# Expert tiles' gate, up and way down in four groups of 32 columns, placed ahead of the weighted sums

### Which function is being tuned?

```python
xn = layernorm(x)                                   # x: 4 x 2048 x 256, f32
q, k, v = split(xn @ W_qkv.T + b_qkv)               # 16 heads of 16
scores = q @ k.T / 4 - slope[h] * |i - j|           # slope[h] = 2 ** (-h / 2)
s = (softmax(scores) @ v) @ W_out.T + b_out
# 8 experts in 2 groups; one group is kept, 2 experts of it per token, and one shared expert
routed = sum_e comb[t, e] * ((silu(xn @ w_gate[e]) * (xn @ w_up[e])) @ w_down[e])
shared = (silu(xn @ sw_gate) * (xn @ sw_up)) @ sw_down
out = x + s * silu(routed + shared)
```

### What does the change do?

Each product of gate and up, and each product of the way down, is issued as four matmuls, each with 32 of the 128 weight columns and its own 32 partitions of the result. The expert parts move behind the scores of all chunks of a step, and single-chunk steps take them at even steps instead of odd ones, so that they stand directly ahead of the weighted sums. The turn of a tile is placed likewise but stays whole.

```diff
         for part, apart in FF_APART:
             least = ff_first + i * FF_EACH if part == "turn" else 0
-            ready = next(st.chunks[0] for s, st in enumerate(STEPS) if (len(st.chunks) > 1 or s % 2 == 1) and st.chunks[0] >= ready + apart and ENDS[st.chunks[0]] >= least)
+            ready = next(st.chunks[0] for s, st in enumerate(STEPS) if (len(st.chunks) > 1 or s % 2 == 0) and st.chunks[0] >= ready + apart and ENDS[st.chunks[0]] >= least)
             FF_AT[i][part] = ready
...
                     for k, (c, wp, xp) in enumerate(PRODUCTS):
-                        mm = pe.matmul(F[:, n * TILE_IN:(n + 1) * TILE_IN], w_of(i, wp, c, n), xT[:, xp, c, :], start=(k == 0), stop=(k == len(PRODUCTS) - 1))
+                        for g in range(BPB):
+                            mine = slice(VW * g, VW * (g + 1))
+                            mm = pe.matmul(F[mine, n * TILE_IN:(n + 1) * TILE_IN], w_of(i, wp, c, n)[:, mine], xT[:, xp, c, :], start=(k == 0),
+                                           stop=(k == len(PRODUCTS) - 1), skip_group_check=True)
                     mm.then_inc(ff_gu, 1)
...
                     for t in range(2):
-                        mm = pe.matmul(F[:, t * D:(t + 1) * D], hid[:, t * P:(t + 1) * P], w[:, i % 3, WGU:WROW],
-                                       start=True, stop=True)
+                        for g in range(BPB):
+                            mm = pe.matmul(F[VW * g:VW * (g + 1), t * D:(t + 1) * D], hid[:, t * P + VW * g:t * P + VW * (g + 1)], w[:, i % 3, WGU:WROW],
+                                           start=True, stop=True, skip_group_check=True)
                     mm.then_inc(ff_down, 1)
...
                         if c in LIST_AT:
                             list_group(LIST_AT.index(c))
+                    for c in STEPS[s].chunks:
                         for i in ff_due("turn", c):
                             turn_tile(i)
                         for i in ff_due("gate", c):
```

### Where does the old version spend its time?

How to read it: one execution, slowest core, us unless ns; L and a number is a source line. 1 busy time by engine, 2 the same in 40 slices (tenths; PEclk the granted TensorE clock), 3 DMA queues, 4 the chain that set the end, 5 groups by cost and what they waited for, 6 DMA issues and landing times. The chain is left out here.

```text
span 1676.0 us, 39911 instructions
## 1 busy us (share of the span) xinstructions
PE 1545.5 (92%) x15352; PEld 678.9 (41%) x15352; DVE 1025.4 (61%) x2709; ACT 1369.7 (82%) x1734; POOL 495.6 (30%) x477
## 2 busy tenths in 40 slices
PE   5998997899989999999999999999999999998986
PEld 3555554223323343333444433334443343322365
DVE  7787875988854454445644544454445444577696
ACT  4787776888988889988889888998889889898821
POOL 1332331000013333333433333334333334122143
PEclk9999998999999999999999999999999999999999
DMA  6758776333343455544445554455554545377795
GB/s 201 261 194 261 246 214 190 88 113 90 90 134 111 131 159 144 140 130 127 136 124 137 152 135 130 131 135 146 133 134 131 133 131 137 103 233 222 218 321 189
DMA packets 197871, 265.28 MB, mean 158 GB/s; under 512 B 87968, under 2 KB 155088, under 8 KB 197424
## 3 DMA queue, kind: packets, MB, share of 16 engines
q1 hardware_dynamic: 165040, 171.44, 37.0%
q0 software_dynamic: 24192, 82.86, 16.3%
q10 hardware_dynamic: 8448, 8.39, 1.4%
HBM read 180.27 MB, written 90.46 MB: 162 GB/s over the span
## 5 line engine op out<-in xcount | busy, mean ns | idle before, releaser
L1457 ACT ACTIVATE probs_att<-SC_att 128x1024 f32<-128x1024 f32 (+10 forms) x1346 | 1126.5, 933 | 135.1 <-PE SC_att L1340 129.9
L1366 PE MATMUL O_att<-probs_att,V_att 128*32 128x512 f32 (+7 forms) x8160 | 666.5, 420 | 40.9 <-DVE probs_att L1484 21.2
L1484 DVE TENSOR_TENSOR probs_att<-probs_att,decay 128x128 f32<-128x128 f32 x1024 | 265.9, 286 | 270.9 <-ACT probs_att L1457 266.7
L1297 POOL DMA_INDIRECT ys<-ys_att,back_of_att x144 | 146.6, 1018 | 465.4 <-DVE ys_att L1548 349.2
L1366 PEld LDWEIGHTS O_att<-probs_att,V_att 128*32 128x32 f32 x8160 | 178.7, 109 | 212.6 <-issue 132.5
L1340 PE MATMUL SC_att<-Q,K_turned_att 64*128 64x512 f16 (+7 forms) x1268 | 223.3, 313 | 11.9 <-issue 5.4
L1340 PE MATMUL SC_att<-Q,K 64*128 64x512 f16 (+9 forms) x1181 | 204.6, 303 | 8.1 <-DVE K_turned_att L1471 7.9
L1340 PEld LDWEIGHTS SC_att<-Q,K_turned_att 64*128 64x128 f16 x1268 | 67.1, 94 | 253.4 <-ACT probs_att L1457 190.7
L1291 POOL DMA_INDIRECT x<-xn,row_of_att x144 | 138.9, 964 | 93.2 <-ACT probs_att L1457 72.6
L1285 POOL DMA_INDIRECT x<-w_rows,owner x72 | 73.5, 1022 | 276.7 <-DVE row_of_att L1531 217.9
L696 POOL TENSOR_TENSOR inverse<-qk_tok,inverse 128x512 f16<-128x512 f32 x64 | 75.3, 1184 | 175.9 <-ACT inverse L728 168.5
(11 more groups left out here) (201 smaller groups left out, 1660.3 us busy)
## 6 DMA issues: line engine op xcount, KB each, us to landing
K<-k_stack SPq DMA_DIRECT2D x86, 256.0 KB
Q<-q_stack SPq DMA_DIRECT2D x86, 256.0 KB
x<-ys POOLq DMA_DIRECT2D x32, 512.0 KB, 5.0
x<-in_x SPq DMA_DIRECT2D x24, 512.0 KB, 6.3
k_stack<-inverse SPq DMA_DIRECT2D x96, 128.0 KB
q_stack<-inverse SPq DMA_DIRECT2D x96, 128.0 KB
inverse<-k_stack SPq DMA_DIRECT2D x42, 256.0 KB
inverse<-q_stack SPq DMA_DIRECT2D x42, 256.0 KB
```

The source lines that it names most:

```text
L1297: nc.gpsimd.indirect_dma_start(keep["ys"], index(back_of[:, t, i:i + 1]), ys[:, i % 2, t, :], None).then_inc(ys_out[i % 2], 16)
L1366: mm = pe.matmul(O[VW * g:VW * (g + 1), col:col + width * len(mine)], V[par][:, k, :], spans[:, j0:j0 + BPB * (len(mine) - 1) + 1:BPB, :], ...
L1457: nc.scalar.activation(probs[home][:, side + chunk.base:side + chunk.base + chunk.width], SC[:, c % SLOTS, start:start + chunk.width], ACT ...
L1484: v.tensor_tensor(diag, diag, decay[:, head_of(chunk.head), :], ALU.mult).then_inc(faded, 1)
```

### How fast was the old version?

| | before |
|---|---|
| time, median of 3 (lowest to highest) | 1680.82 us (1677.79 to 1681.09) |
| profiled execution | 1680.3 us, its span 1676.0 us |
| PE busy | 1545.5 us, 92% |
| ACT busy | 1369.7 us, 82% |
| 900 to 1200 us: PE, ACT busy | 291.62, 266.02 us; clock 1.00 |
| 792 to 824 us, a wide head: PE, ACT busy | 32.00, 29.18 us; clock 1.00 |
| L1406 gate and up: matmuls, busy | 864, 106.8 us |
| L1412 way down: matmuls, busy | 288, 81.4 us |
| L1366 weighted sums: matmuls, busy | 8160, 666.5 us |

### Did it help?

The edit saved 1.1% of the run time.

The changed kernel takes 1663.36 us, median of 4 runs (1656.9 to 1666.25), against 1679.3 (4 runs, 1676.19 to 1681.09). The medians are 15.9 us apart. The ratio is 0.989 with a 95% interval of 0.9864 to 0.9916, which stands for 14 to 23 us less.

What follows compares the result with a forecast made beforehand. TensorE was taken as the bound, busy 291.62 of 300 us in the expert stretch. Saving 0.6 to 0.65 us a tile over 72 tiles, 43 to 47 us, less 10 us lost, gave 1645 us, between 1630 and 1670.

Steps and rivals of the forecast that it cites:

- TensorE's work falls by 43 to 47 us: Expert tiles on TensorE: merged score visits and shared division save 0.6 to 0.65 us a tile, 43 to 47 us over 72.
- a merged visit: Scores around turn, gate and down: two visits cost 0.1 us more than one, so each of the three saves 0.1.
- The 48 narrow matmuls keep up: Gate and up on TensorE: 48 narrow instructions at 27 ns take 1.3 us, against 1.41 for the 12 whole ones.
- the change of division: Switching TensorE's array division costs 0.1 us at gate and up, 0.2 at down; sharing the weighted sums' division saves both.
- I take off 10 us: Wide heads: gate and sums keep TensorE from scores over 2 us, which can starve ScalarE; 10 us of the saving lost.
- The way to a slower kernel, 45 ns for each narrow matmul: Gate and up: 48 instructions take 2.2 us, adding 54 us against 45 saved, giving 1690 us; chance of slower 0.08.

### Why was the prediction right, and which term of it was too small?

The prediction was 1645 us with a range of 1630 to 1670; 1663.36 was measured. The direction, the saving and the kind of loss were right; the gain is half of the 35 us forecast, and the time lies in the range because the range was wide.

**TensorE's work falls by 43 to 47 us: right.** Visit by visit the traces show 45 us. In a wide head a gate and up block costs 1.32 us instead of 1.42, a way down 0.89 instead of 1.06, and the sums behind them 0.97 instead of 1.00; two visits to the scores of 0.32 us become one of 0.54. (The visits that the prediction read, 0.27 us for one chunk and 0.49 for two, give 0.05 for a merged visit and not the 0.1 that it used; their widths differ, and with full chunks 0.1 is right.) The 48 narrow matmuls keep up: their loads of weights start 3 to 5 ns apart in fours, and 27 ns for each is what 1.32 us gives (1.32 / 48).

**What costs is the change of division, and neighbours that share one don't pay it: right.** With the four groups left at their old places between scores, gate and up took 1.43 us and a way down 1.00, and the kernel stood at 1.0006 of before (0.998 to 1.0033). The Trainium skill, page "TensorEngine Tiling (Array Packing)", section Key Properties, says that changing the tiling mode, and not merely the tile, makes TensorE drain; the traces agree, with about 0.1 us for gate and up.

**"I take off 10 us": the term that was too small; it is 28.** The prediction named one loss, that TensorE is away from the scores for longer and ScalarE starves. The main cause of the smaller gain is that, with the expert parts right ahead of the sums, TensorE waits more in its visits to the scores, 67 us where it waited 37 in the stretch that holds all expert tiles. Some 17 of these 30 us are waits for a slot (room for one chunk of scores, of which the kernel has three) that ScalarE has not freed: the loss that was named, 17 us and not 10. Some 14 are waits of the expert parts for their own input at the new places (the way down for VectorE's product above all, from 0 to 8 us), and for these the prediction had no term. Elsewhere in the queue 2 us less are waited, which makes 28.

How slots run out in wide heads, those with full chunks: between two visits to the scores TensorE used to be away for at most 1.42 us (gate and up alone); now gate and up and the sums come in one piece, 2.28 us, and way down and sums 1.86. ScalarE, which takes 0.9 us for a chunk, works off its store and runs short; with the exponentials one after the other it is then full for the next steps, and TensorE, now faster than it there, waits for a slot. From start to start of sums a step without parts takes TensorE 1.53 us, and two chunks take ScalarE 1.83 (three in a row 2.85 us, one alone 1.02). ScalarE in the changed kernel, timeline around a gate and up block:

```profile
800.26 0.47 ACT L1453 ACTIVATE th_att<-F_att,halve_att 128x256 f32<-128x256 f32 x1 [0.33 <-PE F_att L1408]
800.63 7.75 ACT L1462 ACTIVATE probs_att<-SC_att 128x1024 f32<-128x1024 f32 x9
```

It stands 0.33 us for TensorE, and then does nine chunks without a pause. While it is full, no order of TensorE's queue could spare TensorE the waits for its slots.

Two runs show that the places bring the waits and that ScalarE is behind half of them. The new places alone spare 26 us of TensorE's work and gain nothing, 0.9998 of before (0.9981 to 1.0015): the same 26 us came back as waits. With one eighth cut from the exponentials the kernel before gained 1.7 us in that stretch and the changed one 14.6, and the changed one's waits for slots fell from 29 to 12 us.

That the length of the absence does it is shown less firmly. With the up half issued apart from the gate half, so that the longest absence with gate or up is 1.63 us, and the tanh moved out of its way, the stretch was 12.1 us shorter and the waits for slots fell from 29 to 22 us; but 5.3 of the 12.1 us lie in the first head of the stretch, where a transfer for the first tile was awaited for 0.6 us in this trace and for 4.0 to 5.6 in all others. That leaves 7. The whole kernel took 1654.64 us, 12 less than with the tanh moved alone on the same chip.

**Why the change gained 16 to 18 us after all.** The places gain nothing alone and the groups gain nothing alone. Together the groups shorten the very blocks that keep TensorE from the scores (2.41 to 2.28 us, 2.06 to 1.86), and of the 19 us of work by which the change differs from the places alone, 17.2 arrive in the stretch.

**The way to a slower kernel, 45 ns for each narrow matmul: didn't occur**, by the 1.32 us for gate and up.

**What stays open.** No run brings the expert parts' inputs earlier, so that the 14 us they wait for them would come back is argued and not shown; ScalarE's load isn't what sets them, as they stayed (21 and 19 us) when an eighth of the exponentials was cut. The store of three chunks was never made larger. Two other reasons for the waits were tried, neither in a clean trial. With the way down moved nearer to the gate the wait ahead of it stayed (17.0 against 16.0 us), with more of it for VectorE's product (10.6 against 4.5). With the tanh one chunk later ScalarE's wait at it fell from 24.4 to 3.9 us while the kernel took 1666.9 us, no less than the changed kernel, but the way down waited 12.0 us for the product.

### What carries over to other kernels?

Where two engines are both near full, as here before the change, at 96% and 88% of the expert stretch, and pass work through a store of three chunks, work spared on the fuller one can come back as waiting: 28 of 45 us here. Ask of every move for the longest time that it keeps the feeder away, and compare that with what the store holds. Ask also whether the input of the block that was moved is there at its new place. Merging visits saves switches and lengthens absences; try each alone, since here neither half of the change was worth anything without the other.

### What did the runs show of the hardware that was not expected?

A wait of TensorE can hide in time that the profile's page calls busy: 0.16 us between the two chunks of a visit to the scores ahead of a way down, with no idle time shown. In 23 of the 44 such visits in the widest heads more than 0.1 us is lost before the last matmul of the scores. PE's idle time in the stretch grew by 16.0 us (from 44.2 to 60.2), the waiting found from start to start by 28 (71 to 99).

ScalarE takes 1.02 us for one exponential of 1024 columns alone, but 7.75 us for nine in a row, 0.84 each further one; some of the nine belong to the next, narrower head; three full ones in a row took 2.85 us in the kernel before, 0.92 each further one. So its busy time falls when it is fed without gaps: 946.66 us before and 934.56 after, for the same exponentials.
